# A load of token weights with six chunks for four outputs instead of three chunks for eight

## The chip, the cores and the metric

The kernel runs on one core of one Trainium2 chip. The metric is the device time of one execution in microseconds (us). Three executions of the kernel before took 923.17, 925.62 and 930.38 us, so the median is 925.62. The profiled execution is one more, with a time of its own (below).

## What is computed

The first stage, on which the change lies, turns 64 rows of 5000 values into 16 tokens of 128 values each. Weight and mask are multiplied elementwise, and the result is contracted with the input over the 5000 values:

```
B, E, G, P = (64, 16, 5000, 128)          # rows, tokens, values of a row, width of a token
W = weight * mask[None, :, :]             # weight [16, 5000, 128], mask [5000, 128], float32
h = einsum('bg,egp->bep', x, W) + bias    # [64, 16, 128]
h = h + attention(layernorm(h))           # projection, two delta-rule layers with a feed-forward between
h = h + experts(layernorm(h))             # scores, top 8 of 128 x 128 experts, gathered rows, weighted sum
```

The weight is 16 x 5000 x 128 float32 values, 41 MB. Everything behind this stage is untouched by the change.

## The kernel before, in words

The 5000 values are cut into 39 chunks of 128 (GC = 39), one value of each chunk on each of the 128 partitions, and a rest of 8. Since a partition holds 39 neighbouring values, three neighbouring chunks of one output (one of the 16 tokens) are one run of 3 x 128 x 4 = 1536 bytes in memory.

A load (L288, issued by SyncE, SP) brings three chunks (CG = 3) for eight outputs (S // 2) to one of four slots of a ring (RING = 4); a slot holds 3072 values per partition. There are two halves of the outputs with WG = 13 loads each, 26 loads in all. From the fifth load on, SP waits until TensorE has used up the slot (semaphore w_used).

VectorE (DVE) waits for a load, and multiplies it with the mask in place, chunk by chunk: three instructions of 128 x 8 x 128 (L761), each of which raises masked.

TensorE (PE) waits for masked before each chunk and then runs two matmuls (L1380), j = 0 and j = 1. The stationary operand of both is the chunk of the input, 128 rows x 64 columns. The moving operand is 128 x 512, four outputs of the chunk. summed(half, j) is the target in PSUM: bank 0 or 1 for the half, and partitions 0 to 63 for j = 0, 64 to 127 for j = 1. The bank half also says which 64 of the array's 128 columns the matmul uses. Ahead of all loads, four matmuls (L1363) bring the rest of 8 values into the four targets. The program's one matmul of float32 stands in the trace as two matmul records, each with a weight load (PEld) of its own.

When a half of the outputs is summed (n = 12 and n = 25), PE drains and raises h_summed. In VectorE's order the bias, the layer norm of half 0 and the setup of three buffers stand behind load 15 (n == WG + 2); in PE's order the four transposes turn_half(0) stand behind load 18 (n == WG + 5). Half 1 follows behind the last load. ScalarE (ACT) issues the loads of small constants once four loads are used up, 845 KB of other weights (mats) four loads ahead of the end, and 2820 KB of them at the end.

Of the kernel before, what the change touches and what calls it, by code (L numbers as in the profile page):

```python
# [34 lines left out]
B, G = 64, 5000  # L35
S, P = 16, 128
# [6 lines left out]
GC = G // P  # L43
REST = G - GC * P
CG = 3
WG = GC // CG
RING = 4
SLOT = S // 2 * CG * P
EPS = 1e-5


# [33 lines left out]
def build(nc, weight, x_t, mask, packed, bias, rows, fconst, table, h_dram, out):  # L85
    with ExitStack() as ctx:
        def sb(name, shape, dt=F32):
            return ctx.enter_context(nc.sbuf_tensor(name, shape, dt))

        def sem(name):  # L90
            return ctx.enter_context(nc.semaphore(name))
# [13 lines left out]
        mask_mem = sb("mask_mem", [P, (GC + 1) * P])  # L105
        x_mem = sb("x_mem", [P, (GC + 1) * B])
        ring = sb("ring", [P, SLOTS * 2 * P])
        rows_got = ring[:, :].rearrange("p (s n) -> p s n", n=2 * P)
        w_rest = ring[:, RING * SLOT:RING * SLOT + S * P].rearrange("p (e q) -> p e q", e=S)

        def ring_slot(n):
            return ring[:, SLOT * (n % RING):SLOT * (n % RING + 1)]

        h_cols = sb("h_cols", [P, 2, 512])
        h_tok = sb("h_tok", [P, TILES, P])
# [86 lines left out]
        def bank(n, lo=0, hi=512):  # L202
            return ps[:, 512 * n + lo:512 * n + hi]
# [17 lines left out]
        masked, w_used, h_summed, h_copied = sem("masked"), sem("w_used"), sem("h_summed"), sem("h_copied")  # L221
# [53 lines left out]
        @block.sync  # L275
        def _(sp):
            main = GC * P
            w_view = weight[:, 0:main, :].rearrange("e (p c) q -> p e (c q)", p=P)
            sp.dma_start(x_mem[:, 0:GC * B], x_t[0:main, :].rearrange("(p c) b -> p (c b)", p=P)).then_inc(x_landed, 16)
            sp.dma_start(x_mem[0:REST, GC * B:(GC + 1) * B], x_t[main:G, :]).then_inc(x_landed, 16)  # L280
            sp.dma_start(mask_mem[:, 0:main], mask[0:main, :].rearrange("(p c) q -> p (c q)", p=P)).then_inc(mask_landed, 16)
            sp.dma_start(mask_mem[0:REST, main:main + P], mask[main:G, :]).then_inc(mask_landed, 16)
            sp.dma_start(w_rest[0:REST, :, :], weight[:, main:G, :].rearrange("e p q -> p e q")).then_inc(rest_landed, 16)
            for n in range(2 * WG):
                half, grp = n // WG, n % WG
                if n >= RING:
                    sp.wait_ge(w_used, n - RING + 1)
                sp.dma_start(ring_slot(n).rearrange("p (e k) -> p e k", e=S // 2),  # L288
                             w_view[:, S // 2 * half:S // 2 * (half + 1), CG * P * grp:CG * P * (grp + 1)]
                             ).then_inc(w_landed[n % RING], 16)  # L290

            h_view = h_dram.rearrange("b (f j i) q -> j b f (i q)", f=2, j=2)
            sp.wait_ge(h_copied, 2)
            for j in range(2):
                sp.dma_start(h_view[j], h_cols[B * j:B * (j + 1), :, :]).then_inc(h_stored, 16)
            sp.wait_ge(h_stored, 32)
            sp.dma_start(h_tok[:, :, :], h_dram.rearrange("(t a) e q -> (a e) t q", t=TILES)).then_inc(h_loaded, 16)
            out_view = out.rearrange("(t a) e q -> t (a e) q", t=TILES)
            for t in range(TILES):
                sp.wait_ge(out_ready, t + 1)  # L300
                sp.dma_start(out_view[t, :, :], h_tok[:, t, :]).then_inc(out_stored, 16)
            sp.wait_ge(out_stored, 16 * TILES)
# [21 lines left out]
        def _(act):  # L324
# [7 lines left out]
            def move_half(f):  # L332
                act.wait_ge(half_turned, f + 1)
                for j in range(2):
                    e = S // 2 * f + S // 4 * j
                    src = bank(HALF_BANK[f]).rearrange("p (i j b) -> p i j b", i=S // 4, j=2)[:, :, j, :]
                    dst = turned_h[:, :, :].rearrange("p t (a e) -> p e (t a)", e=S)[:, e:e + S // 4, :]
                    nc.scalar.activation(dst, src, ACT.Copy).then_inc(half_moved, 1)  # L338

            move_half(0)  # L340
            act.wait_ge(w_used, 2 * WG - RING)
            act.dma_start(mats[:, 0:EARLY], packed[:, 0:EARLY]).then_inc(mats_landed, 16)
            act.wait_ge(w_used, 2 * WG)
            act.dma_start(mats[:, EARLY:PACKED], packed[:, EARLY:PACKED]).then_inc(late_landed, 16)
            move_half(1)
            act.wait_ge(mats_landed, 16)
# [317 lines left out]
        def _(dve):  # L664
            v = nc.vector
# [28 lines left out]
            def add_half_bias(f):  # L694

                dve.wait_ge(h_summed, f + 1)
                if f == 0:
                    dve.wait_ge(consts_landed, 16 * 4)
                v.tensor_tensor(h_cols[:, f, :], bank(f), bias_cols[:, f, :], ALU.add).then_inc(h_copied, 1)
# [29 lines left out]
            def norm_half(f):  # L729

                dve.wait_ge(h_copied, f + 1)
                hold()
                norm_rows(lambda i: h_cols[:, f, P * i:P * (i + 1)], lambda i: normed_h[f][:, i, :], S // 4, half_normed)
# [9 lines left out]
            def norm_group(n):  # L743
# [8 lines left out]
            v.tensor_tensor(w_rest[0:REST, :, :], w_rest[0:REST, :, :],  # L752
                            mask_mem[0:REST, GC * P:(GC + 1) * P].unsqueeze(1).broadcast_to([REST, S, P]),
                            ALU.mult).then_inc(rest_masked, 1)
            for n in range(2 * WG):
                grp = n % WG
                dve.wait_ge(w_landed[n % RING], 16 * (n // RING + 1))
                for k in range(CG):
                    w = ring_slot(n).rearrange("p (e k) -> p e k", e=S // 2)[:, :, P * k:P * (k + 1)]
                    m = mask_mem[:, P * (CG * grp + k):P * (CG * grp + k + 1)]  # L760
                    v.tensor_tensor(w, w, m.unsqueeze(1).broadcast_to([P, S // 2, P]),  # L761
                                    ALU.mult).then_inc(masked, 1)
                if n == WG + 2:
                    add_half_bias(0)
                    norm_half(0)
                    for dst in (ekc_t, eq_t):
                        v.memset(dst[:, :, :, :], 0.0).then_inc(setup_done, 1)
                    v.tensor_copy(inv[:, :, :], id8.unsqueeze(1).broadcast_to([P, H, N8])).then_inc(setup_done, 1)
# [584 lines left out]
        def _(pe):  # L1353
# [3 lines left out]
            def summed(half, j):  # L1357
                return bank(half)[B * j:B * (j + 1), :].rearrange("p (e q) -> p e q", e=S // 4)

            for half in range(2):  # L1360
                for j in range(2):
                    e = S // 2 * half + S // 4 * j
                    nc.tensor.matmul(summed(half, j), x_mem[0:REST, GC * B:(GC + 1) * B],  # L1363
                                     w_rest[0:REST, e:e + S // 4, :], start=True, stop=False)
            def turn_half(f):
                pe.wait_ge(half_normed, f + 1)
                if f == 0:
                    pe.wait_ge(consts_landed, 16 * 4)
                for i in range(S // 4):
                    last = nc.tensor.transpose(bank(HALF_BANK[f], P * i, P * (i + 1)), normed_h[f][:, i, :], ident)  # L1370
                last.then_inc(half_turned, 1)

            for n in range(2 * WG):
                half, grp = n // WG, n % WG
                w = ring_slot(n).rearrange("p (e c q) -> p e c q", e=S // 2, c=CG)
                for k in range(CG):
                    c = CG * grp + k
                    pe.wait_ge(masked, CG * n + k + 1)
                    for j in range(2):
                        last = nc.tensor.matmul(  # L1380
                            summed(half, j), x_mem[:, B * c:B * (c + 1)], w[:, S // 4 * j:S // 4 * (j + 1), k, :],
                            start=False, stop=(c == GC - 1))
                last.then_inc(w_used, 1)
                if grp == WG - 1:
                    pe.nop(nofuse=True)
                    nc.tensor.drain().then_inc(h_summed, 1)
                if n == WG + 5:
                    turn_half(0)
            turn_half(1)

# [566 lines left out]
```

## Time and profile before

| What | Value |
|---|---|
| Median of three executions | 925.62 us |
| The profiled execution's own time | 929.12 us |
| Its span from first to last instruction | 927.3 us |
| First masking of a load, first matmul L1380 | 17.9 us, 19.8 us |
| Last matmul L1380 | starts at 138.2 us |
| Behind it (attention, experts) | 138.9 to 927.3 us |
| PE busy, of the span | 677.8 us (73%) |
| DVE busy, of the span | 653.1 us (70%) |
| DMA in the first 120 us, of 16 engines | nearly full; 340 to 375 GB/s |
| TensorE's granted clock, mean over the span | 0.817 of 2.4 GHz |

Busy times are sums over the whole span, and say little about one stage. The stage of the change is the first 139 us of 927, and it is read by itself. Times in rows are in us from the span's start unless marked ns.

### The profile page before, as it was taken

To read this page: it belongs to the slowest core of one execution; us is meant where nothing else is said; L and a number is where in the kernel's file an instruction comes from. 1 tells how busy PE (TensorE), PEld (TensorE's weight loads), DVE (VectorE), ACT (ScalarE), POOL (GpSimd) and SP (SyncE) were. 2 spreads that over 40 slices of the span, in tenths; PEclk is the share of its full clock that TensorE was granted. 3 is DMA by queue.
4 is the path that set the end of the run, shared out by engine and by line. 5 is a ranking of instruction groups with operands and counts; after the bars stand their busy time and mean duration, and the time that the engine had idled before them with its cause. 6 is when DMAs were issued, how large, how long until landed. Compare 5 with 4: busy or idle time off the path is not lost.

```text
span 927.3 us, 13336 instructions
## 1 busy us (share of the span) xinstructions
PE 677.8 (73%) x3864; PEld 527.3 (57%) x3864; DVE 653.1 (70%) x2982; ACT 377.7 (41%) x1434; POOL 496.3 (54%) x516
## 2 busy tenths in 40 slices
PE   3777774889788978888978788888878668652245
PEld 0111213667666857776867677777768557552235
DVE  2778976666778789887789688768976774481222
ACT  0000003535435437735473474548263552422243
POOL 0000000000057777777777777777776777777774
PEclk9989796878959879979797798879787786757666
DMA  9999874000023333333333333333333333333332
GB/s 340 357 373 373 305 282 170 1 1 1 1 67 101 107 103 107 105 106 103 103 103 106 103 103 110 100 108 97 106 104 95 107 102 103 107 107 102 105 108 71
DMA packets 55488, 119.46 MB, mean 129 GB/s; under 512 B 8944, under 2 KB 37880, under 8 KB 55032
## 3 DMA queue, kind: packets, MB, share of 16 engines
q0 software_dynamic: 24576, 67.14, 25.2%
q1 hardware_dynamic: 29976, 46.38, 14.4%
q10 hardware_dynamic: 864, 5.10, 1.5%
q8 instruction: 31, 0.51, 0.2%
q14 instruction: 41, 0.34, 0.1%
HBM read 117.53 MB, written 1.05 MB: 128 GB/s over the span
## 4 chain that ended last, share of the span: by engine, by line
PE 27%; POOL 26%; DVE 18%; issue 11%; DMA 10%; ACT 7%; SPq 1%; POOLq 0%; PEldq 0%; DVEq 0%; ACTq 0%; PEld 0%
POOL ring L317 26%; DMA ring<-weight 9%; PE ps L1464 6%; PE ps L1558 5%; PE ps L1458 4%; DVE ring L761 2%; ACT eqk L375 2%; DVE mask_mem L980 2%; ACT slabs L417 1%; PE ps L1421 1%; PE ps L1482 1%; PE ps L1380 1%; PE ps L1436 1%; SPq L288 1%; DVE besti L911 1%
## 5 line engine op out<-in xcount | busy, mean ns | idle before, releaser
L317 POOL DMA_INDIRECT ring<-table,idx_all x512 | 496.1, 969 | 421.0 <-DVE idx_all L954 261.7
L1558 PE MATMUL ps<-ring,mask_mem 128*128 128x128 f32 x992 | 150.4, 317 | 60.0 <-ACT mask_mem L450 33.2
L450 ACT ACTIVATE mask_mem<-fc_sb,val 128x128 f32<-128x128 f32 x496 | 150.5, 392 | 94.2 <-DVE val L1001 74.3
L1558 PEld LDWEIGHTS ps<-ring,mask_mem 128*128 128x128 f32 x992 | 145.1, 231 | 67.6 <-ACT mask_mem L450 35.4
L980 DVE SCALAR_TENSOR_TENSOR mask_mem<-ring,q_now 128x128 f32<-128x128 f32 x496 | 111.5, 289 | 75.8 <-DMA ring<-table,idx_all 75.3
L1380 PE MATMUL ps<-ring,x_mem 128*64 128x512 f32 x312 | 87.6, 669 | 30.9 <-DVE ring L761 28.9
L761 DVE TENSOR_TENSOR ring<-ring,mask_mem 128x1024 f32<-128x1024 f32 x78 | 90.5, 1222 | 23.2 <-DMA ring<-weight 23.2
L1464 PE MATMUL ps<-rhs_v,t8t 128*128 128x64 f32 x512 | 82.6, 321 | 26.2 <-DVE t8t L883 13.2
L1464 PEld LDWEIGHTS ps<-rhs_v,t8t 128*128 128x128 f32 x512 | 78.9, 237 | 34.6 <-issue 20.0
L375 ACT ACTIVATE eqk<-ps,nmax 128x64 f32<-128x64 f32 x256 | 76.4, 331 | 18.7 <-DVE nmax L813 18.7
L401 ACT ACTIVATE y<-ps 128x256 f32<-128x256 f32 x64 | 24.6, 384 | 140.5 <-PE ps L1464 140.3
L1380 PEld LDWEIGHTS ps<-ring,x_mem 128*64 128x64 f32 x312 | 19.0, 148 | 99.5 <-DVE ring L761 89.2
L375 ACT ACTIVATION_READ_ACCUMULATOR eqk<-ps,nmax 128x1 f32 x256 | 57.5, 225 | 0.0
L1458 PE MATMUL ps<-eq_t,h_cols 128*128 128x256 f32 x128 | 44.0, 477 | 5.6 <-ACT eq_t L389 5.6
L338 ACT ACTIVATE turned_h<-ps 128x256 f32<-128x256 f32 x4 | 2.1, 628 | 105.6 <-PE ps L1370 105.6
L1458 PE MATMUL ps<-ekc_t,h_cols 128*128 128x256 f32 x128 | 38.8, 456 | 3.6 <-ACT ekc_t L389 3.5
L1464 PEld LDWEIGHTS ps<-y,u 128*128 128x128 f32 x256 | 38.6, 230 | 4.1 <-issue 4.0
L980 DVE DVE_READ_ACCUMULATOR mask_mem<-ring,q_now 128x1 f32 x496 | 40.4, 81 | 0.2
L1464 PE MATMUL ps<-y,u 128*128 128x64 f32 x256 | 40.1, 314 | 0.6 <-ACT y L401 0.6
L1482 PEld LDWEIGHTS ps<-near,fc_sb 128*128 128x128 f32 x224 | 33.5, 223 | 12.2 <-DVE near L863 10.2
L1547 PE MATMUL ps<-mats,x_mem 64*128 64x128 f32 x256 | 35.6, 308 | 6.4 <-DVE besti L911 5.5
L1482 PE MATMUL ps<-near,fc_sb 128*128 128x56 f32 (+6 forms) x224 | 32.9, 290 | 9.2 <-DVE near L863 8.7
(151 smaller groups left out, 1076.6 us busy)
## 6 DMA issues: line engine op xcount, KB each, us to landing
ring<-weight SPq DMA_DIRECT2D x26, 1536.0 KB, 12.2
ring<-table,idx_all POOLq DMA_INDIRECT x512, 2.8
mats<-packed ACTq DMA_DIRECT2D x1, 2820.0 KB, 10.4
mask_mem<-mask SPq DMA_DIRECT2D x1, 2496.0 KB
x_mem<-x_t SPq DMA_DIRECT2D x1, 1248.0 KB
mats<-packed ACTq DMA_DIRECT2D x1, 845.0 KB, 7.4
fc_sb<-fconst ACTq DMA_DIRECT2D x1, 672.0 KB, 7.2
bias_cols<-bias ACTq DMA_DIRECT2D x2, 256.0 KB, 9.3
```

What stands on the lines that cost most here:

```text
L317: pool.indirect_dma_start(out=rows_got[:, s, :], out_offset=None, in_=table, in_offset=bass.IndirectOffsetOnAxis(ap=idx_all[:, t, s:s + 1] ...
L375: nc.scalar.activation(eqk[:, j, :], bank((KB, QB)[n], D * h, D * (h + 1)), ACT.Exp, bias=nmax[:, j:j + 1], accum_out=esum[:, j:j + 1]).th ...
L401: nc.scalar.activation(y[f][:, :, :], bank(SOLVE[f][n], 0, H // 2 * D), ACT.Copy).then_inc(moved_c[l][f], 1)
L450: last = nc.scalar.activation(diag[:, m % 2, k, :], ident, ACT.Copy, scale=val[:, s:s + 1])
L761: v.tensor_tensor(w, w, m.unsqueeze(1).broadcast_to([P, S // 2, P]), ALU.mult).then_inc(masked, 1)
L980: v.scalar_tensor_tensor(prod[:, k, :], rows_got[:, s, 0:P], 1.0, q_now[:, :], ALU.mult, ALU.mult, accum_out=xd[:, s:s + 1]).then_inc(dott ...
L1380: last = nc.tensor.matmul(summed(half, j), x_mem[:, B * c:B * (c + 1)], w[:, S // 4 * j:S // 4 * (j + 1), k, :], start=False, stop=(c == G ...
L1458: last = mm(bank(SOLVE[g][n], 2 * P * i, 2 * P * (i + 1)), ek_t[:, pair, :], rhs[:, pair, :, :].rearrange("p f q -> p (f q)"), start=True, ...
L1464: last = mm(bank(SOLVE[g][n], w * i, w * (i + 1)), lhs[:, i, :], rhs[:, i, :], start=True, stop=True)
L1482: last = mm(row_bank(k, ROW_AT[k], ROW_AT[k + 1]), select[:, k, :], near[:, :, k + 1:N8], start=True, stop=True)
L1547: last = mm(bank(SCORE_BANK[n], P * i, P * (i + 1)), qh_t[D * c:D * (c + 1), h, :], mat("keys", h)[D * c:D * (c + 1), :], start=True, stop ...
L1558: last = mm(bank(UP, 0, P), diag[:, m % 2, k, :], rows_got[:, s, P:2 * P], start=(s == 0), stop=(s == SLOTS - 1))
```

## The change

The outputs are taken in four quarters instead of two halves. A load brings six chunks for four outputs: runs of 3072 bytes instead of 1536, in the same slot of 3072 values per partition. 39 chunks are six loads of six and a seventh of three, so a quarter has seven loads (QUARTER = 7), and there are 28 loads, four of them half as large. The masking takes three chunks at once (128 x 4 x 384, 52 instructions in place of 78). PE runs one matmul per chunk and quarter, so that 156 stay 156, and waits for masked once per three chunks. The target is summed(q // 2, q % 2). Half 0 is normed behind load 16, and transposed behind load 19.

```diff
--- before.py
+++ after.py
@@ -43,9 +43,13 @@
 GC = G // P
 REST = G - GC * P
 CG = 3
-WG = GC // CG
 RING = 4
-SLOT = S // 2 * CG * P
+SLOT = S // 4 * 2 * CG * P
+LOADS = [(q, c, min(c + 2 * CG, GC)) for q in range(4) for c in range(0, GC, 2 * CG)]
+QUARTER = len(LOADS) // 4
+MASKED = [0]
+for _, _first, _end in LOADS:
+    MASKED.append(MASKED[-1] + (_end - _first) // CG)
 EPS = 1e-5
 
 
@@ -109,7 +113,9 @@
         w_rest = ring[:, RING * SLOT:RING * SLOT + S * P].rearrange("p (e q) -> p e q", e=S)
 
         def ring_slot(n):
-            return ring[:, SLOT * (n % RING):SLOT * (n % RING + 1)]
+            _, first, end = LOADS[n]
+            at_slot = SLOT * (n % RING)
+            return ring[:, at_slot:at_slot + S // 4 * (end - first) * P].rearrange("p (e k) -> p e k", e=S // 4)
 
         h_cols = sb("h_cols", [P, 2, 512])
         h_tok = sb("h_tok", [P, TILES, P])
@@ -281,12 +287,10 @@
             sp.dma_start(mask_mem[:, 0:main], mask[0:main, :].rearrange("(p c) q -> p (c q)", p=P)).then_inc(mask_landed, 16)
             sp.dma_start(mask_mem[0:REST, main:main + P], mask[main:G, :]).then_inc(mask_landed, 16)
             sp.dma_start(w_rest[0:REST, :, :], weight[:, main:G, :].rearrange("e p q -> p e q")).then_inc(rest_landed, 16)
-            for n in range(2 * WG):
-                half, grp = n // WG, n % WG
+            for n, (q, first, end) in enumerate(LOADS):
                 if n >= RING:
                     sp.wait_ge(w_used, n - RING + 1)
-                sp.dma_start(ring_slot(n).rearrange("p (e k) -> p e k", e=S // 2),
-                             w_view[:, S // 2 * half:S // 2 * (half + 1), CG * P * grp:CG * P * (grp + 1)]
+                sp.dma_start(ring_slot(n), w_view[:, S // 4 * q:S // 4 * (q + 1), P * first:P * end]
                              ).then_inc(w_landed[n % RING], 16)
 
             h_view = h_dram.rearrange("b (f j i) q -> j b f (i q)", f=2, j=2)
@@ -338,9 +342,9 @@
                     nc.scalar.activation(dst, src, ACT.Copy).then_inc(half_moved, 1)
 
             move_half(0)
-            act.wait_ge(w_used, 2 * WG - RING)
+            act.wait_ge(w_used, len(LOADS) - RING)
             act.dma_start(mats[:, 0:EARLY], packed[:, 0:EARLY]).then_inc(mats_landed, 16)
-            act.wait_ge(w_used, 2 * WG)
+            act.wait_ge(w_used, len(LOADS))
             act.dma_start(mats[:, EARLY:PACKED], packed[:, EARLY:PACKED]).then_inc(late_landed, 16)
             move_half(1)
             act.wait_ge(mats_landed, 16)
@@ -752,15 +756,14 @@
             v.tensor_tensor(w_rest[0:REST, :, :], w_rest[0:REST, :, :],
                             mask_mem[0:REST, GC * P:(GC + 1) * P].unsqueeze(1).broadcast_to([REST, S, P]),
                             ALU.mult).then_inc(rest_masked, 1)
-            for n in range(2 * WG):
-                grp = n % WG
+            for n, (q, first, end) in enumerate(LOADS):
                 dve.wait_ge(w_landed[n % RING], 16 * (n // RING + 1))
-                for k in range(CG):
-                    w = ring_slot(n).rearrange("p (e k) -> p e k", e=S // 2)[:, :, P * k:P * (k + 1)]
-                    m = mask_mem[:, P * (CG * grp + k):P * (CG * grp + k + 1)]
-                    v.tensor_tensor(w, w, m.unsqueeze(1).broadcast_to([P, S // 2, P]),
+                for c in range(first, end, CG):
+                    w = ring_slot(n)[:, :, P * (c - first):P * (c - first + CG)]
+                    m = mask_mem[:, P * c:P * (c + CG)]
+                    v.tensor_tensor(w, w, m.unsqueeze(1).broadcast_to([P, S // 4, CG * P]),
                                     ALU.mult).then_inc(masked, 1)
-                if n == WG + 2:
+                if n == 2 * QUARTER + 2:
                     add_half_bias(0)
                     norm_half(0)
                     for dst in (ekc_t, eq_t):
@@ -1370,21 +1373,18 @@
                     last = nc.tensor.transpose(bank(HALF_BANK[f], P * i, P * (i + 1)), normed_h[f][:, i, :], ident)
                 last.then_inc(half_turned, 1)
 
-            for n in range(2 * WG):
-                half, grp = n // WG, n % WG
-                w = ring_slot(n).rearrange("p (e c q) -> p e c q", e=S // 2, c=CG)
-                for k in range(CG):
-                    c = CG * grp + k
-                    pe.wait_ge(masked, CG * n + k + 1)
-                    for j in range(2):
-                        last = nc.tensor.matmul(
-                            summed(half, j), x_mem[:, B * c:B * (c + 1)], w[:, S // 4 * j:S // 4 * (j + 1), k, :],
-                            start=False, stop=(c == GC - 1))
+            for n, (q, first, end) in enumerate(LOADS):
+                w = ring_slot(n).rearrange("p e (c q) -> p e c q", q=P)
+                for c in range(first, end):
+                    if (c - first) % CG == 0:
+                        pe.wait_ge(masked, MASKED[n] + (c - first) // CG + 1)
+                    last = nc.tensor.matmul(summed(q // 2, q % 2), x_mem[:, B * c:B * (c + 1)], w[:, :, c - first, :],
+                                            start=False, stop=(c == GC - 1))
                 last.then_inc(w_used, 1)
-                if grp == WG - 1:
+                if n % QUARTER == QUARTER - 1 and q % 2 == 1:
                     pe.nop(nofuse=True)
                     nc.tensor.drain().then_inc(h_summed, 1)
-                if n == WG + 5:
+                if n == 2 * QUARTER + 5:
                     turn_half(0)
             turn_half(1)
 
```

SyncE's queue, at the loads (L288 before, L293 in the changed kernel). Before:

```order
DMA ring<-weight 8x16x128
DMA ring<-weight 128x8x384 x4
DMA ring<-weight 128x8x384 [waits w_used] x22
DMA h_dram<-h_cols 128x1x512 [waits h_copied]
```

And changed:

```order
DMA ring<-weight 8x16x128
DMA ring<-weight 128x4x768 x4
DMA ring<-weight 128x4x768 [waits w_used] x2
DMA ring<-weight 128x4x384 [waits w_used]
DMA ring<-weight 128x4x768 [waits w_used] x6
DMA ring<-weight 128x4x384 [waits w_used]
```

26 equal loads have become 28, and each seventh is half a load.

TensorE's matmuls of the first chunks (ps is PSUM, ring the masked weights). Before, two for each masked chunk, to the two halves of the array's columns in turn:

```order
MATMUL ps<-ring,x_mem 64x512 [waits rest_masked,x_landed]
MATMUL ps<-ring,x_mem 64x512 x3
MATMUL ps<-ring,x_mem 64x512 [waits masked]
MATMUL ps<-ring,x_mem 64x512
MATMUL ps<-ring,x_mem 64x512 [waits masked]
MATMUL ps<-ring,x_mem 64x512
```

And changed, where the 39 matmuls of a quarter go one behind the other to the same 64 columns:

```order
MATMUL ps<-ring,x_mem 64x512 [waits rest_masked,x_landed]
MATMUL ps<-ring,x_mem 64x512 x3
MATMUL ps<-ring,x_mem 64x512 [waits masked]
MATMUL ps<-ring,x_mem 64x512 x2
MATMUL ps<-ring,x_mem 64x512 [waits masked]
MATMUL ps<-ring,x_mem 64x512 x2
```

The number of matmuls is the same; what changed is that neighbours no longer alternate between the two column halves, and that a wait stands before every third.

## Rows read from the trace of the kernel before

**Rows 1.** The chain of waits in the first 140 us: share of that time by line

```profile
by line: DMA ring<-weight 57.7%; DVE ring L761 15.0%; PE ps L1380 8.6%; SPq L288 8.1%; issue 2.2%; DVE group_stats L706 1.0%; DVE h_cols L699 0.9%; DVE t8t L726 0.8%; PEldq L1386 0.7%; DVE ekc_t L767 0.7%; DVE eq_t L767 0.7%; DVE group_rs L
```

**Rows 2.** The timeline of VectorE and TensorE in mid-stage: start, length, group [idle before, releaser]

```profile
61.12 3.50 DVE L761 TENSOR_TENSOR ring<-ring,mask_mem 128x1024 f32<-128x1024 f32 x3 [0.72 <-DMA ring<-weight]
65.34 3.50 DVE L761 TENSOR_TENSOR ring<-ring,mask_mem 128x1024 f32<-128x1024 f32 x3 [0.72 <-DMA ring<-weight]
...
66.62 3.35 PE L1380 MATMUL ps<-ring,x_mem 128*64 128x512 f32 x12 [0.87 <-DVE ring L761]
```

**Rows 3.** The tile ring up to 140 us: ns min/median/max, first and last start; landing times

```profile
L1380 PE MATMUL ps<-ring,x_mem x312: 592/593/1116, 19.8 to 138.2; 128*64 128x512 f32 x156
L761 DVE TENSOR_TENSOR ring<-ring,mask_mem x78: 1216/1220/1231, 17.9 to 136.4; 128x1024 f32<-128x1024 f32 x78
...
DMA to landing us min/median/max: 6.9/12.2/18.8
```

**Rows 4.** L1380 in four stretches: length, PE busy (x), PEld busy (x), granted clock, DMA

```profile
20.70:24.10 3.40, 3.40 (x10) 0.95 (x8) 1.00 1.07 374
25.50:27.20 1.70, 1.70 (x10) 0.56 (x8) 1.00 1.07 376
48.92:52.32 3.40, 3.39 (x8) 0.95 (x10) 0.50 1.06 371
```

**Rows 5.** The chain of waits, two single matmuls 128x512 that use all 128 columns

```profile
175.54 0.86 PE ps L1427 x2
...
208.46 1.81 PE ps L1432 x2
```

**Rows 6.** L1547 (matmuls on 64 of 128 rows) in two stretches, columns as rows 4

```profile
247.90:248.46 0.56, 0.54 (x4) 0.55 (x5) 1.00 0.00 0
248.46:249.10 0.64, 0.64 (x12) 0.64 (x11) 1.00 0.00 0
```

**Rows 7.** The timeline of TensorE at the four matmuls of the rest (8 rows)

```profile
16.19 3.68 PE L1363 MATMUL ps<-ring,x_mem 8*64 8x512 f32 x8 [16.19 <-DVE ring L752]
```

**Rows 8.** All engines by stretch: PE, PEld, DVE, ACT, POOL busy (x), clock, DMA share, GB/s

```profile
42.50:45.60 3.10, 1.07 (x4) 0.19 (x4) 0.00 (x0) 0.00 (x0) 0.00 (x0) 1.00 1.06 261
45.70:48.90 3.20, 0.00 (x0) 0.00 (x0) 1.25 (x2) 0.00 (x0) 0.00 (x0) 0.50 1.07 370
48.90:52.50 3.60, 3.57 (x10) 1.05 (x12) 2.87 (x3) 0.00 (x0) 0.00 (x0) 0.50 1.07 372
52.50:87.00 34.50, 26.60 (x102) 4.92 (x98) 27.93 (x25) 0.00 (x0) 0.00 (x0) 1.00 1.07 373
...
99.00:103.70 4.70, 4.64 (x12) 1.43 (x14) 4.70 (x6) 0.00 (x0) 0.00 (x0) 0.50 0.59 206
103.70:127.00 23.30, 20.56 (x86) 4.80 (x82) 21.45 (x19) 1.08 (x2) 0.00 (x0) 1.00 0.98 343
```

**Rows 9.** The timeline of VectorE around the norm of half 0 and at the end

```profile
89.83 0.68 DVE L699 TENSOR_TENSOR h_cols<-ps,bias_cols 128x512 f32<-128x512 f32 x1
...
97.79 17.11 DVE L761 TENSOR_TENSOR ring<-ring,mask_mem 128x1024 f32<-128x1024 f32 x15
...
134.16 3.50 DVE L761 TENSOR_TENSOR ring<-ring,mask_mem 128x1024 f32<-128x1024 f32 x3 [0.66 <-DMA ring<-weight]
138.88 0.69 DVE L699 TENSOR_TENSOR h_cols<-ps,bias_cols 128x512 f32<-128x512 f32 x1 [1.23 <-PEq L1386]
```

**Rows 10.** All engines by stretch, columns as rows 8: mask loading (runs of 19968 bytes), then weights

```profile
6.00:9.00 3.00, 0.00 (x0) 0.00 (x0) 0.00 (x0) 0.00 (x0) 0.00 (x0) 1.00 1.00 426
...
61.10:69.50 8.40, 6.44 (x27) 1.19 (x24) 7.00 (x6) 0.00 (x0) 0.00 (x0) 1.00 1.07 373
```

**Rows 11.** The chain of waits, four transposes of turn_half(1) at the lower clock

```profile
144.49 1.13 PE ps L1370 x4
```

## The prediction

> **What bounds the kernel now.** The page of the profile gives the span, 927.3 us, and shows the DMA engines nearly full in its first slices; the change touches that stage alone. So I read the chain of waits of the first 140 us [rows 1]: loads of weights are 57.7% of it, the masking on VectorE 15.0%, the matmuls L1380 8.6%. Next the timeline in mid-stage [rows 2]: every 4.21 us (65.34 less 61.12) a load is masked in 3.50 us, after 0.72 us of waiting for DMA, and PE's twelve records take 3.35 us, after 0.87 us of waiting for VectorE. The reader is to see three paces for one load of 1536 KB: DMA 4.21 us, VectorE 3.50, and PE, whose 3.35 us include waits between chunks. DMA ends last. What PE needs without these waits decides this case, and comes from the windows.
>
> **PE's price of a matmul.** Each matmul has two records and two weight loads. L1380 makes 8 weight loads, so 4 matmuls, in 3.40 us at 20.7 and 48.92, and in 1.70 us at 25.5 [rows 4]: 0.85 us a matmul at 1.2 GHz, 0.425 at 2.4. (The clock column reads 1.00 before 25.2 since the trace has no clock record there; the pitch shows the lower level.) A single 128x512 matmul that uses all columns takes 1.81 us at the lower level and 0.86 at the higher [rows 5]. So L1380's matmuls cost half of what their moving operand costs elsewhere. The reason in the code is that j = 0 and j = 1 go to different column halves and run at the same time: 1.70 us is the price of a pair. That neighbours on one part of the array don't overlap, and those on two parts do, is shown for rows by L1547: 5 weight loads in 0.56 us while one half has work, 11 in 0.64 us once the other joins [rows 6]. The trace has no run of matmuls on one column half alone. I bound one by the rows: from below 0.43 (overlap is kept), from above 0.86 at 2.4 GHz and 1.81 at 1.2, and take 0.853 and 1.705, twice the pitch of rows 4, because a quarter's matmuls all name the same 64 columns.
>
> The Trainium skill, "TensorE: Matmul & The Clock Gate", Part 3, says that matmuls with a small stationary operand run concurrently when their outputs lie in distinct column groups. It speaks against this change, whose neighbours lie in one group. By it the sum is the one below; if 0.43 held for every matmul, it would be the faster rival's. By that rule, the trace agrees with the doubled rate of rows 4 against rows 5.
>
> **The sum, part by part.**
> 1. Loads: the same 40.9 MB, 28 in place of 26. Runs of 3072 bytes lie between 1536 bytes (373 GB/s) and the mask's 19968 (426 GB/s) [rows 10], so a full load takes 3.7 to 4.2 us. SP still issues one per slot used; two more issues stand in a queue that mostly waits. Landing takes 6.9 us at the least [rows 3]. All of it hides if PE needs more than 4.21 / 6 = 0.70 us a matmul.
> 2. Masking: 1024 values cost 1.14 us in a train (17.11 / 15) [rows 9], so 1536 cost at most 1.71, two of them 3.42 per load: no change, under PE. PE's first matmul of a load waits for three chunks masked instead of one, some 0.5 us, hidden as soon as PE is behind the ring.
> 3. Matmuls: 156 as before. A full load costs PE 6 x 0.853 = 5.12 us at 2.4 GHz, or 10.2 at 1.2. Either is above DMA's 4.21: PE becomes the bound, the ring stays full, and DMA waits for w_used.
> 4. The tail behind the last landing: before 138.88 - 134.16 = 4.7 us [rows 9]; the half load would leave 1.7 for masking and three matmuls. It is worth nothing where PE is the bound.
>
> The clock decides the size. It fell after PE had been nearly idle (1.07 us busy in the 3.10 from 42.5). What PE did before it rose: at 48.9 PE starts again with pairs and is at 2.4 GHz from 52.5, 3.6 us later; at 99.0 it takes 4.7 us [rows 8]. At 16.19 it starts without a gap to follow, and is at 1.2 GHz still at 24.1 [rows 4], by the pitch up to 25: some 9 us. The difference is what fills the array: the first 3.6 us are matmuls on 8 of 128 rows [rows 7], and counted from L1380's start at 19.8 the rise comes after 5.4 us. So matmuls that leave most of the array empty did not raise the clock. From 19.8 on the changed kernel fills only half of the columns, at every moment. The trace has no such stretch; its nearest row, rows 7, leaves the clock low. I take 1.2 GHz for the whole stage.
>
> PE then starts at 19.8, runs 156 x 1.705 = 266.0 us, and turn_half(0), 1.1 us [rows 11]: end at 286.9. Before, the last pair starts at 138.2 [rows 3] and ends 0.43 later, at 138.6. The shift is +148.3 us. Nothing hides it: VectorE's norm of half 0 (8.0 us, 89.8 to 97.8 [rows 9]) falls under three loads of 10.2 us in the ring, and the rest of the kernel begins with half 1. The 788 us behind the stage are taken as they are. Against its own time, 929.12 + 148.3 = 1077.4 for the profiled execution; that one stands 3.5 above the median, and the median becomes 925.6 + 148.3 = 1073.9, rounded 1074.
>
> **Rivals.**
> - *PE is the bound, but the clock rises.* For it: at 2.4 GHz the clock stays for 34.5 us of pairs that leave PE idle for 8 [rows 8], and here PE would have hardly a gap. Against it: rows 7. Some 2.7 us of the stage are lost at the lower level up to 25.2, then 156 x 0.853 = 133.1, turn_half(0) 0.7, and 2 us behind the norm: load 17 is masked 20 us after load 12 is used up (6.9 and 3.4 to land and mask load 16, 8.0 for the norm, 1.7), when PE, past 2.6 for the half load 13 and 15.4 for three more, has waited since 18. The end is at 158.3, +19.7 us: 945 us.
> - *Faster: matmuls to one column half overlap after all*, two records in flight as in rows 4, a matmul at 0.43 us. It decides below 0.70 us a matmul. DMA stays the bound; its 26 load times shrink by 0 to 0.5 us each, of which I take 0.25, or 6.5, and the tail by 1.3 (three matmuls of 0.43 and 1.7 against 3.5 and 1.1): 918 us. Against it: rows 5 and 6.
> - *The ring hides it*: only if single-half matmuls cost about 0.70 us. DMA and PE would balance, 924 to 928 us. No row has such a price.
> - *The clock rises for part of the stage*, for instance where one quarter's last matmul overlaps the next one's first: each quarter at 2.4 GHz takes 33 us off, so 975 to 1041.
>
> The Trainium skill, "TensorE: Matmul & The Clock Gate", Part 1, says that the clock follows how busy the engine has been, and that gaps between bursts let it fall. By that rule a PE that is always busy runs at the higher level, the first rival.
>
> **How the numbers follow.** All columns low clock: 0.50. High clock: 0.33. Partly risen: 0.06. Faster: 0.07. Balance: 0.04. The likeliest gives 1074, with a range of its own from 1062 to 1084 (an overlap of neighbours where a quarter begins saves up to 1.7 us at each of two places, 3.4; 1.81 instead of 1.705 a matmul could add 16 but includes the fill of a single one; executions spread over 7). The rival at 945 weighs more than 0.2, so the range takes it in: 938 to 1084, which leaves 0.11 out. About 1% is what a measurement of this kernel can tell from no change. Slower by more: 0.50 + 0.33 + 0.06 = 0.89. Within it: 0.04 and a little of the faster case, 0.05. Faster: 0.06.
>
> **What the changed profile would show.** The doubled price: matmul records of the stage come singly, one per 0.43 or 0.85 us, with PE busy above 95% from 19.8 on. PE as the bound: PE hardly waits for VectorE; VectorE waits for DMA, DMA for PE, and the DMA share is near 0.4 at the low clock, 0.8 at the high. The clock: a granted share of 0.5 up to 287 us, or a rise near 25. The masking: 52 instructions of at most 1.75 us. The prediction is wrong if records still start in twos, and wrong in size if the clock rises.

## The result and the profile after

The changed kernel takes 944.79 us (median of four, 943.61 to 945.83) against 924.39 us for the kernel before: the ratio is 1.0193, with a 95% interval of 1.0158 to 1.0228. It is slower, by 20 us (the interval lies above 1; whether the loss is more than 2% it leaves open), where 148 us more were forecast. The time is that of the first rival, 945 us.

The profiled execution has a span of 942.6 us. The costliest groups of its first 165 us (busy us, mean ns of one | idle before it, and what ended the idle time):

```profile
L1381 PE MATMUL ps<-ring,x_mem 128*64 128x512 f32 x312 | 135.5, 601 | 1.8 <-DVE ring L764 1.6
L764 DVE TENSOR_TENSOR ring<-ring,mask_mem 128x1536 f32<-128x1536 f32 x52 | 88.8, 1755 | 36.0 <-DMA ring<-weight 36.0
L1381 PEld LDWEIGHTS ps<-ring,x_mem 128*64 128x64 f32 x312 | 42.5, 139 | 94.8 <-issue 88.9 <-DVE ring L764 5.9
```

PE is busy for 135.5 us with the same 156 matmuls, and waits only 1.8 us. Its timeline shows the two waits within the stage:

```profile
56.39 49.45 PE L1381 MATMUL ps<-ring,x_mem 128*64 128x512 f32 x114 [0.52 <-DVE ring L764]
106.97 15.66 PE L1381 MATMUL ps<-ring,x_mem 128*64 128x512 f32 x36 [1.12 <-DVE ring L764]
```

VectorE has the slack now: 36.0 us of waiting for loads. The chain of waits of the first 165 us has turned round as well; before, the loads led it with 57.7% [rows 1]:

```profile
by line: PE ps L1381 43.9%; DMA ring<-weight 22.3%; issue 7.7%; DVE ring L764 5.3%; PEldq L1386 4.7%; PEld ps L1381 2.6%; PE ps L1366 2.2%; DVE ring L756 1.4%; DVE t8t L730 1.4%; DVE group_stats L710 1.1%; PE ps L1373 1.0%; DVE h_cols L703 
```

Matmuls L1381 by stretch, which answers to [rows 4] (length, PE busy, PEld busy, clock, DMA share, GB/s; ahead of the first rise the clock column has no record to read, as in [rows 4]):

```profile
20.90:24.31 3.41, 3.41 (x5) 0.92 (x4) 1.00 1.03 402
24.80:28.21 3.41, 3.41 (x9) 1.10 (x8) 1.00 1.02 396
```

Four weight loads, so two matmuls, in 3.41 us: 1.705 us each at 1.2 GHz. Then eight, so four matmuls: 0.853 us each at 2.4 GHz, twice the 0.425 of [rows 4]. So the clock rose between 24.3 and 24.8 us. It stayed up as long as PE ran half-column matmuls, and fell once PE had stood still at the end of the stage:

```profile
24.50:150.00 125.50, 123.75 (x295) 39.31 (x294) 89.23 (x77) 2.34 (x3) 0.00 (x0) 1.00 0.86 306
...
157.90:161.00 3.10, 0.00 (x0) 0.00 (x0) 2.72 (x15) 0.00 (x0) 0.00 (x0) 0.99 0.76 233
161.00:171.00 10.00, 5.61 (x21) 4.46 (x21) 5.69 (x29) 1.20 (x3) 0.00 (x0) 0.50 0.73 282
```

The end of the stage in VectorE's timeline, which answers to the last two of [rows 9]:

```profile
146.92 1.76 DVE L764 TENSOR_TENSOR ring<-ring,mask_mem 128x1536 f32<-128x1536 f32 x1 [0.68 <-DMA ring<-weight]
157.84 0.69 DVE L703 TENSOR_TENSOR h_cols<-ps,bias_cols 128x512 f32<-128x512 f32 x1 [9.16 <-PEq L1386]
```

VectorE has masked the last load at 148.7 us and waits 9.16 us for PE; before, it waited 1.23. The bias of half 1 starts at 157.84 us instead of 138.88, which is 18.96 us later. Behind it lie 784.8 us of span instead of 788.4. In the twelve traces of this case, whose programs are the same there, that part takes 780 to 791 us, so nothing here shows the 3.6 us to be an effect of the change.

### The profile page after: what moved, and what is told of

Read it like the earlier page. It is cut to its first block, busy times and chain, and to the rows that moved or that the text cites. A ratio compares the mean times of both kernels' runs of the same rounds, so it can differ in the third digit from the quotient of the medians.

```text
span 942.6 us, 13312 instructions
## 1 busy us (share of the span) xinstructions
PE 723.8 (77%) x3864; PEld 549.4 (58%) x3864; DVE 651.2 (69%) x2956; ACT 377.7 (40%) x1434; POOL 495.0 (53%) x516
## 3 DMA queue, kind: packets, MB, share of 16 engines
q0 software_dynamic: 24576, 67.14, 24.8%
## 4 chain that ended last, share of the span: by engine, by line
POOL 32%; PE 28%; DVE 15%; issue 14%; DMA 5%; ACT 4%; PEldq 1%; PEld 0%; SPq 0%; POOLq 0%; DVEq 0%; ACTq 0%
POOL ring L321 32%; PE ps L1381 8%; PE ps L1464 6%; DMA ring<-weight 4%; PE ps L1558 3%; PE ps L1458 3%; DVE besti L914 1%; PE ps L1436 1%; DVE mask_mem L983 1%; PE ps L1421 1%; ACT slabs L421 1%; ACT eqk L379 1%; DVE best L911 1%; DMA ring<-table,idx_all 1%; DVE inv L879 1%
## 5 line engine op out<-in xcount | busy, mean ns | idle before, releaser
L1381 PE MATMUL ps<-ring,x_mem 128*64 128x512 f32 x312 | 135.5, 601 | 1.8 <-DVE ring L764 1.6
L764 DVE TENSOR_TENSOR ring<-ring,mask_mem 128x1536 f32<-128x1536 f32 x52 | 88.8, 1755 | 36.0 <-DMA ring<-weight 36.0
L1381 PEld LDWEIGHTS ps<-ring,x_mem 128*64 128x64 f32 x312 | 42.5, 139 | 94.8 <-issue 88.9
L1458 PE MATMUL ps<-eq_t,h_cols 128*128 128x256 f32 x128 | 41.7, 457 | 5.7 <-ACT eq_t L393 5.7
L1547 PE MATMUL ps<-mats,x_mem 64*128 64x128 f32 x256 | 35.5, 308 | 6.0 <-DVE besti L914 5.2
L1519 PE MATMUL ps<-mats,x_mem 128*128 128x128 f32 x128 | 21.2, 316 | 22.8 <-ACT x_mem L425 21.3
```

The costliest lines, as they stand in the source:

```text
L764: v.tensor_tensor(w, w, m.unsqueeze(1).broadcast_to([P, S // 4, CG * P]), ALU.mult).then_inc(masked, 1)
L1381: last = nc.tensor.matmul(summed(q // 2, q % 2), x_mem[:, B * c:B * (c + 1)], w[:, :, c - first, :], start=False, stop=(c == GC - 1))
L1458: last = mm(bank(SOLVE[g][n], 2 * P * i, 2 * P * (i + 1)), ek_t[:, pair, :], rhs[:, pair, :, :].rearrange("p f q -> p (f q)"), start=True, ...
L1547: last = mm(bank(SCORE_BANK[n], P * i, P * (i + 1)), qh_t[D * c:D * (c + 1), h, :], mat("keys", h)[D * c:D * (c + 1), :], start=True, stop ...
```

## The experiments

**Turns on the two column halves, with six-chunk loads.** Each load holds two outputs of each half, and each chunk is two matmuls of 256 values that alternate:

```diff
-                sp.dma_start(ring_slot(n), w_view[:, S // 4 * q:S // 4 * (q + 1), P * first:P * end]
-                             ).then_inc(w_landed[n % RING], 16)
+                f, g = q // 2, q % 2
+                for j in range(2):
+                    sp.dma_start(ring_slot(n)[:, 2 * j:2 * (j + 1), :],
+                                 w_pairs[:, f, j, g, :, P * first:P * end]).then_inc(w_landed[n % RING], 16)
...
-                    last = nc.tensor.matmul(summed(q // 2, q % 2), x_mem[:, B * c:B * (c + 1)], w[:, :, c - first, :],
+                    for j in range(2):
+                        last = nc.tensor.matmul(summed(q // 2, j)[:, 2 * (q % 2):2 * (q % 2 + 1), :],
+                                                x_mem[:, B * c:B * (c + 1)], w[:, 2 * j:2 * (j + 1), c - first, :],
...
```

(Left out are the view of the weight that the loads take, the wait for two issues per load and the stop flag, which now comes with the last chunk of the second quarter of a half.)

> The changed kernel with its six-chunk loads, but each load holds two outputs of each column half (two issues of 768 KB per load), and each chunk runs as two matmuls of 256 values that go to the two column halves in turn. Theory A (the loss is the doubled price of matmuls that stay on one column half): the pairs cost 0.43 us a chunk, 2.6 us per load, DMA is the bound again, and the kernel takes 916 to 926 us. Rival B (the loss comes from the loads of six chunks, the masking by three or the late norm, whatever PE does): 940 to 946 us as in the changed kernel.

Measured: 924.09 us, ratio to the kernel before 0.9989 (0.9960 to 1.0017). The loss is gone, with six-chunk loads, masking by three and the later norm all in place, so Rival B falls. A load is masked every 3.9 us here, not every 4.21 [rows 2]; VectorE's timeline in mid-stage:

```profile
56.89 3.43 DVE L766 TENSOR_TENSOR ring<-ring,mask_mem 128x1536 f32<-128x1536 f32 x2 [0.54 <-DMA ring<-weight]
60.81 3.43 DVE L766 TENSOR_TENSOR ring<-ring,mask_mem 128x1536 f32<-128x1536 f32 x2 [0.49 <-DMA ring<-weight]
```

0.3 us less on 24 full loads is 7 us, yet the stage ends at 137.64 us, only 1.2 earlier. The stretches of this kernel around the norm of half 0 show where they went (all engines' busy times, clock, DMA share, GB/s):

```profile
87.00:94.00 7.00, 0.75 (x8) 0.23 (x4) 6.16 (x28) 0.00 (x0) 0.00 (x0) 0.76 1.03 393
94.00:100.00 6.00, 4.45 (x22) 2.56 (x24) 6.00 (x4) 0.00 (x0) 0.00 (x0) 0.50 0.17 59
100.00:107.00 7.00, 7.00 (x62) 4.33 (x60) 5.50 (x4) 0.26 (x1) 0.00 (x0) 0.94 0.70 251
```

VectorE holds the ring for 7.6 us of norm and clearings. The loads already issued land meanwhile, then DMA stands at 59 GB/s for 6 us. That no slot is free then is the reading; the fifth slot below tests it.

**One column half in the kernel before.** Nothing of its loads, masks or waits is changed. The targets move, and two more matmuls of the rest of 8 values (not shown) fill the upper halves of banks 0 and 1, which nothing else writes now:

```diff
             def summed(half, j):
-                return bank(half)[B * j:B * (j + 1), :].rearrange("p (e q) -> p e q", e=S // 4)
+                return bank(half + 4 * j)[0:B, :].rearrange("p (e q) -> p e q", e=S // 4)
```

> The kernel before with all its loads, masks and waits, but j = 1 writes to bank 4 or 5 on partitions 0 to 63, so that both matmuls of a chunk use one column half. The upper halves of banks 0 and 1 hold the rest of 8 values alone, so the outputs are not the reference's. Theory A: each matmul costs 0.853 us, PE becomes the bound at 5.12 us per load, L1380 is busy about 133 us and the kernel takes 943 to 950 us (the matmuls of the rest are serial too, up to 3 us). Rival B: no change from before, 921 to 930 us.

Measured: 947.82 us, ratio 1.0217 (1.0175 to 1.0258). The groups of its first 165 us:

```profile
L1383 PE MATMUL ps<-ring,x_mem 128*64 128x512 f32 x312 | 137.1, 602 | 0.1
```

The price of the matmuls alone makes the whole loss, without a longer run, a quarter or a half load. Its stage ends at 161.07 us, 3.2 later than the changed kernel's 157.84. Its first matmul L1383 starts at 23.3 us instead of 20.0, behind the rest's matmuls, which are serial too, as was allowed for. With the experiment above, the cause of the loss is shown from both sides.

**Three to one half, then three to the other.** In the kernel before, the loops over j and k are exchanged:

```diff
-                for k in range(CG):
-                    c = CG * grp + k
-                    pe.wait_ge(masked, CG * n + k + 1)
-                    for j in range(2):
+                for j in range(2):
+                    for k in range(CG):
+                        c = CG * grp + k
+                        if j == 0:
+                            pe.wait_ge(masked, CG * n + k + 1)
```

> The kernel before, with the six matmuls of a load in another order: three to the first column half, then three to the second. Theory A, if PE takes up work only in program order: two records of a load overlap where the half changes, a load costs 4.3 us of PE against DMA's 4.21, and the kernel takes 927 to 935 us. If PE looks ahead far enough to run the second half's matmuls beside the first's, it stays at 921 to 930. Rival B: 921 to 930 us as well.

Measured: 926.88 us, ratio 1.0022 (0.9992 to 1.0053), just under the first range (927 to 935) and inside the second. Its matmuls by stretch, one load each:

```profile
60.50:64.72 4.22, 4.09 (x12) 1.13 (x12) 1.00 1.07 373
64.72:68.94 4.22, 4.09 (x12) 1.13 (x12) 1.00 1.07 373
```

Twelve weight loads, six matmuls, in 4.09 us of busy time: serial they would take 5.12. So part of them overlapped, but not all. PE fills the load's 4.22 us almost wholly and is just not the bound in mid-stage. The stage ends at 141.86 us, 3.0 later than before, since at its end VectorE waits 2.94 us for PE instead of 1.23, and its last train of masks starts 1.3 us later. The time cannot tell program order from a wider look-ahead, but the timeline of VectorE and of the weight loads can:

```profile
57.00 3.50 DVE L761 TENSOR_TENSOR ring<-ring,mask_mem 128x1024 f32<-128x1024 f32 x3 [1.66 <-DMA ring<-weight]
60.55 0.20 PEld L1381 LDWEIGHTS ps<-ring,x_mem 128*64 128x64 f32 x4 [0.94 <-DVE ring L761]
61.04 0.14 PEld L1381 LDWEIGHTS ps<-ring,x_mem 128*64 128x64 f32 x1 [0.29 <-issue]
```

The third chunk of a load is masked at 60.49 us. Within 0.01 us of each other its matmul on the first half (records at 60.548 and 61.028 us) and the next matmul, on the second half (60.555 and 61.035), begin. So the second half does not wait for the last record of the first, which program order would ask for. Yet its chunk had been masked 2.3 us earlier: the wait for the third chunk, while it was not met, held what stands behind it as well.

**Matmuls on 32 and on 64 rows.** Two runs on the clock, the step that the prediction had least rows for:

```diff
-                    last = nc.tensor.matmul(summed(q // 2, q % 2), x_mem[:, B * c:B * (c + 1)], w[:, :, c - first, :],
+                    last = nc.tensor.matmul(summed(q // 2, q % 2), x_mem[0:32, B * c:B * (c + 1)], w[0:32, :, c - first, :],
```

(and 0:64 in the other).

> The changed kernel, with its 156 matmuls on the first 32 of 128 partitions only; the other 96 rows of each chunk are left out of the sum. It asks what kept the clock low up to 25 us in the kernel before. If matmuls on few rows don't raise the clock, whereas matmuls on half of the columns do: PE stays at 1.2 GHz, the stage ends near 287 us and the kernel takes about 1075 us. If rows matter as little as columns do: clock at 2.4 GHz from 24 us on, 945 us as in the changed kernel.

> The changed kernel, with its 156 matmuls on the first 64 of 128 partitions; the other rows of each chunk are left out. With 32 rows the clock stayed at 1.2 GHz and the stage ended at 281 us. Theory A (filled rows count, filled columns don't): half of the rows is too little as well, the end is near 281 us and the time near 1073 us. Rival B: half of the array is enough whichever way it is cut, as with half of the columns: the clock rises near 24 us, 945 us.

Measured: 1072.86 and 1067.69 us. Matmuls L1381 on 32 rows, where the changed kernel had reached the higher level, and over the stage:

```profile
24.90:28.30 3.40, 3.40 (x5) 0.88 (x4) 1.00 0.99 383
28.30:280.00 251.70, 250.62 (x302) 65.50 (x301) 1.00 0.43 147
```

And on 64 rows:

```profile
28.30:280.00 251.70, 250.62 (x302) 66.60 (x301) 1.00 0.43 147
```

Four weight loads in 3.40 us where the changed kernel has eight; and 301 in 251.7 us are 0.836 us a record, 1.67 a matmul: the lower level for the whole stage, though PE hardly pauses. (The clock column reads 1.00, as it does wherever the trace has no record yet.) A matmul in the middle of a quarter takes 1.705 us; the mean is less because four records run beside the last four of the old half at each of two changes of quarter. The stage ends at 281.2 and 281.4 us.

**Matmuls on 32 columns.** The same question for columns:

```diff
-                    last = nc.tensor.matmul(summed(q // 2, q % 2), x_mem[:, B * c:B * (c + 1)], w[:, :, c - first, :],
+                    last = nc.tensor.matmul(summed(q // 2, q % 2)[0:B if c == GC - 1 else 32],
+                                            x_mem[:, B * c:B * c + (B if c == GC - 1 else 32)], w[:, :, c - first, :],
```

> The changed kernel with matmuls on all 128 rows but on the first 32 columns of their half (152 of the 156; the last of each quarter uses 64); half of the input rows are left out of the sum. Theory A (filled rows raise the clock, filled columns don't matter): clock at 2.4 GHz from 21 to 28 us on, stage ends at 156 to 159 us, 943 to 947 us. Rival B (some share of the whole array must be filled; half of the columns was just enough): 1.2 GHz, end near 281 us, 1068 to 1073 us.

Measured: 942.16 us, and the stage ends at 160.38, 1.4 later than the latest that was expected. The clock rose about 1 us later than in the changed kernel, and no records ran side by side where a quarter begins; why they did not is open. Its matmuls around the rise:

```profile
20.90:24.30 3.40, 3.40 (x6) 0.69 (x5) 1.00 1.03 402
25.50:28.90 3.40, 3.40 (x9) 0.88 (x8) 1.00 0.83 323
```

Eight weight loads in 3.40 us from 25.5 on: the higher level, with a quarter of the columns in use. This and the run on 64 rows fill the same share of the array, a quarter: 64 rows x 64 columns are not the half that the expectation of that run calls them. The one kept the lower level, the other did not, so Rival B falls, and what decides is how many rows are filled, not how much of the array. Both row runs used the first rows alone, on 64 columns; 64 rows on all columns, or on both row halves in turn, were not run.

**A deeper ring.** The ring gets a fifth slot (w_rest moves to mats, which lands much later), and GpSimd clears ekc_t and eq_t in VectorE's place:

```diff
-RING = 4
+RING = 5
-        w_rest = ring[:, RING * SLOT:RING * SLOT + S * P].rearrange("p (e q) -> p e q", e=S)
+        w_rest = mats[:, 0:S * P].rearrange("p (e q) -> p e q", e=S)
...
         def _(pool):
+            for dst in (ekc_t, eq_t):
+                nc.gpsimd.memset(dst[:, :, :, :], 0.0).then_inc(setup_done, 1)
```

> The pairs kernel (six-chunk loads, matmuls in turns on the two column halves) with a ring of five slots; the rest of the weights is placed where the other weights land later, and the two clearings of ekc_t and eq_t are done by GpSimd instead of VectorE, so that VectorE's norm of half 0 holds the ring for 6 us instead of 8. Theory A (the shorter load time of 3072-byte runs, 3.90 against 4.21 us, was given back because the ring ran full behind the norm and DMA idled): the stage ends 5 to 8 us earlier than the 137.6 us of the pairs kernel, and the kernel takes 915 to 920 us. Rival B (VectorE's 3.43 us per load and the constants' traffic set the end anyway): the stage ends within 2 us of 137.6, 922 to 926 us.

> The kernel before with the same ring of five slots and the clearings on GpSimd, loads of three chunks for eight outputs as before. Theory A: its loads stay at 4.21 us and DMA never idles long, so it gains less than the pairs kernel does, 1 to 4 us of 926. Rival B (the deeper ring and the shorter hold are worth the same whatever the loads): the same gain as the pairs kernel's.

> The changed kernel with a ring of five slots and the clearings on GpSimd, which made the pairs kernel 1% faster than the kernel before. Theory A (PE is the bound, since its matmuls stay on one column half): it can win back only the 1.6 us that PE waited in the changed kernel, 941 to 945 us. Rival B (the changed kernel, too, lacks loads in time): 930 to 936 us.

> The pairs kernel with a ring of five slots alone; the clearings stay on VectorE. Theory A (the full ring stopped DMA behind the norm): most of the gain of the ring and the clearings together (924 to 915 us) comes from the fifth slot, 915 to 919 us. Rival B (the 2 us of clearings on VectorE did it): 920 to 923 us.

| Kernel | Stage ends (us) | Median (us) | Ratio to before (95%) |
|---|---|---|---|
| before | 138.88 | 924.39 to 927.83, by comparison | 1 |
| pairs | 137.64 | 924.09 | 0.9989 (0.9960 to 1.0017) |
| pairs, fifth slot alone | 132.26 | 922.75 | 0.9945 (0.9920 to 0.9970) |
| pairs, fifth slot and clearings moved | 129.90 | 914.88 | 0.9893 (0.9860 to 0.9926) |
| before, fifth slot and clearings moved | 135.06 | 920.38 | 0.9962 (0.9933 to 0.9991) |
| changed kernel | 157.84 | 944.79 | 1.0193 (1.0158 to 1.0228) |
| changed, fifth slot and clearings moved | 154.28 | 942.19 | 1.0144 (1.0101 to 1.0186) |

(The stage's end is the start of the bias of half 1 in VectorE's timeline of the profiled execution.) With both edits the pairs kernel's stage ends 7.7 us earlier, the time is 1.07% under that of before, and the longer runs pay: the same edits give the kernel before a stage 3.8 us shorter. (The 914.88 us lie just under the 915 to 920 expected, the 7.7 us within 5 to 8.) The pairs kernel with both, around its norm:

```profile
93.00:100.00 7.00, 6.92 (x50) 4.29 (x52) 7.00 (x6) 0.00 (x0) 0.00 (x0) 0.76 0.96 347
100.00:107.00 7.00, 6.81 (x60) 3.79 (x58) 7.00 (x5) 1.08 (x2) 0.00 (x0) 1.00 1.03 409
```

DMA moves 347 GB/s where it stood at 59. By the stage's end the fifth slot brings 5.4 us of the 7.7 and the clearings 2.4, as Theory A had it. By the medians it would be 0.4% and 0.5%, and the fifth slot's 922.75 us lies in Rival B's range; the part behind the stage took 791 us in that profile, against 783 with both edits, for the same program. I take the stage's ends for the split, and leave open what the medians' half of it is.

The changed kernel gained 3.6 us in its stage, 2 more than its PE had waited. Its matmuls, where the second quarter begins:

```profile
49.80:54.10 4.30, 4.30 (x11) 1.37 (x10) 1.00 0.88 324
54.10:55.50 1.40, 1.40 (x8) 0.58 (x7) 1.00 1.07 292
```

Ten weight loads in 4.3 us, then seven in 1.4. Where the half changes, PE runs the first four records of the new half beside the last four of the old one, if their load is masked already: the first of the new half starts at 54.17 us, the last of the old one at 55.45. In the changed kernel this happened at the fourth quarter alone, since at the second PE had to wait for the mask (the 0.52 us above); in this one at both:

```profile
124.00:125.40 1.40, 1.40 (x8) 0.58 (x7) 1.00 0.71 213
```

Four records of 0.43 us are 1.7 us, which with a start 0.2 us earlier makes the 2 us. The ratio still says 1.0144: PE stays the bound.

## Why the prediction was wrong, point by point

- **What bounds the kernel** (loads at 4.21 us, VectorE below, PE hidden): right. Taking the price up made PE the bound at once in the one-half kernel.
- **The price of a matmul, 0.853 us at 2.4 GHz and 1.705 at 1.2**, twice the pitch of pairs: right to the digit, 0.853 and 1.705 in the rows above. No overlap within a half was seen; where a quarter begins there is some, as the range allowed for. The doubled price is the cause of the loss.
- **PE as the bound, DMA and masking hidden**: right. Masking cost 1.755 us per instruction in the group's mean against at most 1.71 forecast in a train, and it was hidden. Of the changed kernel's 1.8 us of PE waits, 1.12 stood behind the norm, where 2 were forecast.
- **The tail**: right, worth nothing here; VectorE waited 9.16 us for PE at the end.
- **The clock at 1.2 GHz for the whole stage**: this is the step that failed. The prediction said that "matmuls that leave most of the array empty did not raise the clock", and priced the term at 156 x 1.705 = 266.0 us. It took 135.5 us of PE busy time, since the clock rose before 24.8 us. The reading of rows 7 was sound as far as it went: few rows do keep the clock low. With 32 and 64 rows the very forecast came true, 1072.86 and 1067.69 us against 1074, with the stage's end at 281 us against 286.9; the 6 us between are the overlap at two changes of quarter, 3.4 us each at 1.2 GHz, where the range had 1.7. What was wrong is the step from rows to columns. Rows 7 differ from a full matmul in rows alone, since their matmuls ran in pairs that used all columns, and I carried them over to a stretch that has all rows and half of the columns.
- **The first rival** had the rest: end of PE's work at 158.3 us, measured 157.6 (the last record starts at 157.2), and 945 us, measured 944.79. That the time agrees to 0.2 us is luck: the part behind the stage alone differs by up to 11 us among the twelve traces, and the overlap of 1.7 us before the fourth quarter stands in no term. The Trainium skill, "TensorE: Matmul & The Clock Gate", Part 1, says that the clock follows how busy the engine has been. The trace of the changed kernel agrees, with the higher level from 24.8 to 161 us; the traces with 32 and 64 rows do not: there PE was busy almost without a pause for 260 us at the lower level, and the measurement decides.
- **The faster rival** (two records in flight on one half): wrong, and its gain of 0.25 us a load was near, 0.3 us measured in the pairs kernel. It didn't show in the time there, because the ring ran full behind the norm. (Its tail is 4.6 us against 3.0 by the figures given, so 1.6 less, not 1.3.)
- **The chances**: 0.50 for the low clock rested on one stretch of 3.6 us, against 0.33. The range reached over both, so that the measured time lies inside it says nothing for the clock step.

## What to carry to other kernels

Before loads are reshaped, look at which part of TensorE's array each neighbouring matmul writes to: two matmuls with 64 columns cost as much as one when they alternate between the halves, and this factor of two was worth more here than any length of a run. A stage that is bound by loads has a limit right behind it; work out each engine's need per load without its waits, and whether a longer hold of one engine (a norm) lets the ring run full, because then a faster load gives nothing. When a row stands in for a case that the trace does not show, list in what it differs, and carry over only what differs in the same thing.

## What the runs showed of the hardware

- Which part of the array is empty matters to the granted clock. Matmuls without a pause on 128 rows and 64 or 32 columns had it at 2.4 GHz from 24.8 and 25.5 us on; on 64 or 32 rows and 64 columns, the first of which fills as much of the array as 128 rows and 32 columns, it stayed at 1.2 GHz for 260 us, and the kernel took 1068 and 1073 us instead of 945.
- TensorE started matmuls of the other column half ahead of earlier ones that queued for the current half, by 1.28 us where a quarter begins: 7 weight loads in 1.4 us, against 10 in 4.3 us within a quarter. Three and three in turn cost 4.09 us for six matmuls instead of 5.12. A wait for a mask that was not met held the matmuls behind it, those of the other half too.
- Loads in runs of 3072 bytes took 3.9 us for 1536 KB, those in runs of 1536 bytes 4.21 us. The Trainium skill, "DMA: Bandwidth & Descriptors", section "Why small descriptors are slow (HBM only)", says that each packet has a fixed overhead; the 7% here agree in direction.
